# Attention units on a table of seven shared PSUM banks, in a new order, with extra matmuls only at entry and in the first units

**Profiler page.** The page is one execution under the profiler, slowest core; times in us unless marked ns, Lnnn a source line. Parts: engine busy times, 40 slices in busy tenths (PEclk is TensorE's granted clock), DMA queues, the critical chain, the costliest instruction groups (busy, mean ns, idle before and its releaser), DMA issues.

```text
span 1033.5 us, 15598 instructions
## 1 busy us (share of the span) xinstructions
PE 875.4 (85%) x5533; PEld 605.7 (59%) x5574; DVE 634.2 (61%) x1341; ACT 375.8 (36%) x596; POOL 272.4 (26%) x339
## 2 busy tenths in 40 slices
PE   5389968889869808888699999999998798896998
PEld 2367745445457604555677777777776444553665
DVE  7666576677754585344555555555555677777544
ACT  3122236666603322444132232322222276664000
POOL 6444201111143231002014444444441011113020
PEclk9999968999969958999689999999999699998799
DMA  7523100000321000000033535353430000002001
GB/s 199 117 74 107 56 1 3 4 4 3 81 57 31 11 0 1 3 2 33 1 97 114 145 109 140 107 140 107 140 107 21 1 3 3 4 3 65 20 1 41
DMA packets 21141, 55.70 MB, mean 54 GB/s; under 512 B 4434, under 2 KB 8618, under 8 KB 20774
## 3 DMA queue, kind: packets, MB, share of 16 engines
q1 hardware_dynamic: 21084, 54.94, 18.7%
HBM read 51.46 MB, written 2.90 MB: 53 GB/s over the span
## 4 chain that ended last, share of the span: by engine, by line
PE 73%; DVE 15%; issue 6%; ACT 3%; POOL 1%; DMA 1%; SPq 0%; ACTq 0%; DVEq 0%; POOLq 0%
PE ps L79 14%; PE ps L80 13%; PE ps L81 13%; PE ps L887 7%; PE ps L1024 6%; PE ps L970 4%; DVE mx L1555 3%; PE ps L925 2%; PE ps L903 2%; DVE bst L1326 2%; PE ps L739 1%; PE ps L1120 1%; PE ps L944 1%; DVE root L1341 1%; PE ps L990 1%
## 5 line engine op out<-in xcount | busy, mean ns | idle before, releaser
L1555 DVE TENSOR_REDUCE mx<-ps 128x2 f32<-128x512 f32 (+1 forms) x320 | 196.5, 659 | 113.3 <-PE ps L925 68.7
L1264 ACT ACTIVATE e<-ps 128x1024 f32<-128x1024 f32 (+1 forms) x160 | 156.2, 983 | 56.1 <-PE ps L970 36.0
L79 PE MATMUL ps<-zhl,wh 128*128 128x512 f32 x352 | 144.4, 410 | 0.0
L628 POOL TENSOR_TENSOR wh<-raw,one 128x768 fp32r<-128x768 f32 (+1 forms) x48 | 69.2, 1441 | 276.0 <-PE ps L81 255.7
L80 PE MATMUL ps<-zhl,wh 128*128 128x512 f32 x352 | 141.2, 401 | 0.0
L81 PE MATMUL ps<-zhl,wl 128*128 128x512 f32 x352 | 140.8, 400 | 0.0
L1220 ACT CAST qT<-e 128x512 fp32r<-128x512 f32 x96 | 59.5, 620 | 207.9 <-DVE e L1495 195.4
L1502 DVE TENSOR_TENSOR qT<-e,qT 128x512 fp32r<-128x512 f32 x96 | 86.5, 901 | 65.9 <-ACT qT L1220 64.5
L1483 DVE TENSOR_TENSOR e<-e,ps 128x512 f32<-128x512 f32 x80 | 55.0, 688 | 78.9 <-PE ps L81 78.9
L631 POOL TENSOR_TENSOR wl<-raw,wh 128x768 fp32r<-128x768 f32 (+1 forms) x48 | 97.9, 2039 | 3.8
L887 PE MATMUL ps<-mask_k,identb 128*128 128x512 bf16 x253 | 75.9, 416 | 26.1 <-DVE mx L1555 19.4
(11 more groups left out here) (187 smaller groups left out, 1309.9 us busy)
## 6 DMA issues: line engine op xcount, KB each, us to landing
qT<-wsc SPq DMA_DIRECT2D x38, 512.0 KB, 4.1
raw<-in_experts SPq DMA_DIRECT2D x40, 384.0 KB, 4.4
kbuf<-kst SPq DMA_DIRECT2D x8, 832.0 KB
raw<-in_experts SPq DMA_DIRECT2D x8, 256.0 KB, 3.4
raw<-in_experts SPq DMA_DIRECT2D x4, 512.0 KB, 3.7
kbuf<-kst SPq DMA_DIRECT2D x2, 800.0 KB
qT<-mT SPq DMA_DIRECT2D x80, 8.0 KB
x<-in_x SPq DMA_DIRECT2D x2, 512.0 KB, 4.7
```

The source lines that it names most:

```text
L79: pe.matmul(out, Lh, Rh, start=start and first, stop=False, skip_group_check=True)
L628: pool.tensor_tensor(wh[:, eb, 0:cols], raw[:, eb, 0:cols], one[:, :].broadcast_to([P, cols]), ALU.mult).then_inc(sem(f"f{L}_hi{eb}"), 1)
L1264: act.activation(dst, src, ACT.Exp, scale=hd.scale).then_inc(sem(f"a_e{half}"), 1)
L1555: dve.tensor_reduce(columns, rows, AX_X, ALU.max).then_inc(sem("a_max"), 1)
```

**Old kernel.**

- median of three runs: 1036.7 us (1035.61 to 1037.52)
- the profiled execution's own time: 1035.33 us
- its span in the trace: 1033.5 us
- granted TensorE clock, mean over the span: 0.927
- busy: PE, DVE, ACT, POOL: 875.4, 634.2, 375.8, 272.4 us
- the reductions of the maxima (320): 196.5 us of DVE
- the exponentials (160): 156.2 us of ACT
- the extra matmuls (253 recorded): 75.9 us of PE

**Task.**

```python
def _L3_xattn_ref(q, k, v):                  # layer 1 computes the same
    B, S, E = (2, 256, 256); QH, KVH = (32, 8); D = E // QH; G = QH // KVH
    b, s, _ = q.shape
    qh = q.reshape(b, s, KVH, G, D).transpose(0, 2, 3, 1, 4)
    kh = k.reshape(b, s, KVH, D).transpose(0, 2, 1, 3)
    vh = v.reshape(b, s, KVH, D).transpose(0, 2, 1, 3)
    scores = jnp.einsum('bkgsd,bktd->bkgst', qh, kh) * scale
    attn = jax.nn.softmax(scores, axis=-1) / DROPOUT
    out = jnp.einsum('bkgst,bktd->bkgsd', attn, vh)
    return out.transpose(0, 3, 1, 2, 4).reshape(b, s, E)
...
x = x + _L1_xattn_ref(_layernorm(x, axis=-1), ctx_512, ctx_512)
x = x + _L1_ffn_ref(...)
x = x + _L2_xattn_ref(_layernorm(x, axis=-1), ctx_512, ctx_512, q_norm_w, k_norm_w, w_out)   # causal
x = x + _L2_ffn_ref(...)
x = x + _L3_xattn_ref(_layernorm(x, axis=-1), ctx_512, ctx_512)
x = x + _L3_ffn_ref(...)
```

**Patch.** The transposed scores and the ring of a grouped layer share seven banks by a fixed table; a bank is free when its last reader has signalled. The units of a grouped layer are issued in two alternating orders. The extra matmuls stand ahead of the first turned queries (eight) and in the first six iterations of a layer (5, 5, 5, 5, 3, 3) and nowhere else. In the causal layer the ring keeps three banks, and each pair of score matmuls becomes one with twice the columns. ACT's and DVE's orders follow.

```diff
+ENTRY = 8
+EARLY = (5, 5, 5, 5, 3, 3)
+MAX_BANKS = ((2, 6, 2, 3), (6, 2, 3, 0))
+ST_BANKS = (0, 1, 4, 5)
+TB_BANK, MT_BANK, SUM_BANK = 5, 1, 4
+FIRST_BANKS = (2, 1)
+READ_ORDER = ((0, 1, 2, 3), (1, 3, 0, 2))
...
-        return ((s + 3) // 2,) if s % 2 and (s + 3) // 2 < 16 else ()
+        return (s // 2 + 1,) if s % 2 == 0 and 1 < s // 2 + 1 < 16 else ()
...
-    def take(self, key, signal, count, marked=True):
-        self.turns[key] = len(self.read)
-        self.read.append((signal, count))
+    def take(self, key, bank, signal, count, marked=True):
+
+        self.banks[key] = bank
+        self.earlier[key] = self.reader.pop(bank, None)
+        self.reader[bank] = (signal, count)
...
                 def to_rows(n, extra):
 
                     b, cp = divmod(n, 4)
+                    free(hd, ("tb", n))
+                    out = ps[:, hd.bank(("tb", n)), :]
+                    if n == 0:
+                        pe.wait_ge(sem("az"), hd.tile0 + 1)
+                    fill(out, extra)
                     if n % 4 == 0:
                         pe.wait_ge(sem("zz_hi"), hd.tile0 + 2 * b + 2)
...
-                    free(hd, ("tb", n))
-                    out = ps[:, hd.bank(("tb", n)), :]
-                    fill(out, extra)
...
-                    if U >= 1:
-                        pe.wait_ge(sem(f"a_e{half}"), hd.unit0 + U)
+                    for i in (2 * half, 2 * half + 1):
+                        free(hd, ("st", U, i))
...
-                    for i in (0, 1):
-                        for r in (0, 1):
-                            ins = pe.matmul(banks[r][:, i, :], kbuf[rows[r], k, b * S + tt * P:b * S + (tt + 1) * P],
-                                            qT[rows[r], b, 2 * k + i, tt * P:S], start=False, stop=i == 1,
-                                            skip_group_check=True)
+                    for r in (0, 1):
+                        ins = pe.matmul(banks[r], kbuf[rows[r], k, b * S + tt * P:b * S + (tt + 1) * P],
+                                        qT[rows[r], b, 2 * k:2 * k + 2, tt * P:S], start=False, stop=True,
+                                        skip_group_check=True)
...
                 for n in hd.tb_at(-1):
-                    to_rows(n, 4 if n else 0)
+                    to_rows(n, 0 if n else ENTRY)
                 for s in hd.iterations():
                     sU, vU = s - LAG, s - LAG - 1
-                    extra = 4 if not hd.causal or s < LAG else 2
-                    scores_in(sU, 0)
+                    extra = EARLY[s] if s < len(EARLY) else 0
+                    n, g = hd.step_at(s), hd.group_at(s)
                     if s < hd.units:
                         queries_in(s)
-                    maxima_in(s, 0)
-                    values(vU, 0)
-                    values(vU, 1)
-                    scores_in(sU, 1)
-                    maxima_in(s, 1)
-                    if hd.step_at(s) is not None:
-                        turn_max(hd.step_at(s), 0 if hd.tb_at(s) else extra)
-                    if hd.group_at(s) is not None:
-                        turn_sums(hd.group_at(s))
-                    for n in hd.tb_at(s):
-                        to_rows(n, extra)
+                    if hd.causal:
+                        scores_in(sU, 0)
+                        max_causal(s, 0)
+                        values(vU, 0)
+                        values(vU, 1)
+                        scores_in(sU, 1)
+                        max_causal(s, 1)
+                        if n is not None:
+                            turn_max(n, 0 if hd.tb_at(s) else extra)
+                        if g is not None:
+                            turn_sums(g)
+                        for k in hd.tb_at(s):
+                            to_rows(k, extra)
+                    elif s % 2 == 0:
+                        max_head(s, 0, extra)
+                        for k in hd.tb_at(s):
+                            to_rows(k, 0)
+                        if g is not None:
+                            turn_sums(g)
+                        max_head(s, 1)
+                        scores_in(sU, 0)
+                        max_head(s, 3)
+                        max_head(s, 2)
+                        scores_in(sU, 1)
+                        values(vU, 0)
+                        values(vU, 1)
+                    else:
+                        max_head(s, 0, extra)
+                        max_head(s, 3)
+                        max_head(s, 1)
+                        if n is not None:
+                            turn_max(n, 0)
+                        max_head(s, 2)
+                        scores_in(sU, 1)
+                        values(vU, 0)
+                        values(vU, 1)
+                        scores_in(sU, 0)
+                        if g is not None:
+                            turn_sums(g)
...
-                    for half in (0, 1):
+                    for half in (0, 1) if hd.causal or s % 2 == 0 else (1, 0):
...
-                    for chunk in range(hd.chunks):
+                    order = range(hd.chunks) if hd.causal else READ_ORDER[s % 2]
+                    maxima(s, order[0])
+                    if g is not None and not hd.causal:
+                        collect(g)
+                    for chunk in order[1:]:
                         maxima(s, chunk)
```

More of the change, by code:

```diff
@@ L121, in __init__ @@
         self.added0 = before.added0 + (0 if before.causal else before.groups) if before else 0
-        self.turns, self.marks, self.read = {}, {}, []
+        self.banks, self.earlier, self.marks, self.reader, self.turn = {}, {}, {}, {}, 0
         self.plan()
@@ L133, in tb_at @@
             return (s + 3,) if s + 3 < 16 else ()
-        return ((s + 3) // 2,) if s % 2 and (s + 3) // 2 < 16 else ()
+        return (s // 2 + 1,) if s % 2 == 0 and 1 < s // 2 + 1 < 16 else ()
     def step_at(self, s):
-        n = s // 2 - 1
-        return n if s % 2 == 0 and 0 <= n < self.steps else None
+        if self.causal:
+            n = s // 2 - 1 if s % 2 == 0 else -1
+        else:
+            n = s // 2 - 1 if s % 2 else -1
+        return n if 0 <= n < self.steps else None
     def group_at(self, s):
@@ L144, in group_at @@
             g = s - 6
+        elif s <= self.units:
+            g = (s - 8) // 2 if s % 2 == 0 else -1
         else:
@@ L147, in group_at, with out_at @@
         return g if 0 <= g < self.groups else None
+    def out_at(self, s):
+        if self.causal:
+            return self.group_at(s)
+        return (s - 6) // 2 if s % 2 == 0 and 0 <= (s - 6) // 2 < self.groups else None
     def late(self, n):
-        first = (0, 2) if self.causal else (2, 5)
+        first = (0, 2) if self.causal else (3, 8)
         return {first[0]: (4, 5), first[1]: (6, 7)}.get(n, ())
     def high_at(self, s):
-        first = {1: (4, 5), 5: (6, 7)} if self.causal else {5: (4,), 6: (5,), 12: (6,), 13: (7,)}
+        first = {1: (4, 5), 5: (6, 7)} if self.causal else {6: (4,), 7: (5,), 14: (6,), 15: (7,)}
@@ L157, in high_at, with oldest @@
         return first.get(s, ())
-    def take(self, key, signal, count, marked=True):
-        self.turns[key] = len(self.read)
-        self.read.append((signal, count))
+    def take(self, key, bank, signal, count, marked=True):
+        self.banks[key] = bank
+        self.earlier[key] = self.reader.pop(bank, None)
+        self.reader[bank] = (signal, count)
         if marked:
             self.marks[key] = len(self.marks) + 1
+    def oldest(self):
+        if self.causal:
+            self.turn += 1
+            return (self.turn - 1) % RING
+        return next(iter(self.reader))
@@ new lines, in take_max, with take_scores @@
+    def take_max(self, s, c):
+        if s < self.units:
+            at = c if self.causal else READ_ORDER[s % 2].index(c)
+            bank = self.oldest() if self.causal else MAX_BANKS[s % 2][c]
+            self.take(("max", s, c), bank, "a_max", self.chunk0 + s * self.chunks + at + 1)
+    def take_scores(self, s, half):
+        U = s - LAG
+        if 0 <= U < self.units:
+            for i in (2 * half, 2 * half + 1):
+                bank = ST_BANK + i if self.causal else ST_BANKS[i]
+                self.take(("st", U, i), bank, f"a_e{half}", self.unit0 + U + 1, False)
@@ new lines, in take_step, with take_sum, take_rows @@
+    def take_step(self, s):
+        if self.step_at(s) is not None:
+            self.take(("mT", self.step_at(s)), self.oldest() if self.causal else MT_BANK, "a_mT",
+                      self.step0 + self.step_at(s) + 1)
+    def take_sum(self, s):
+        g = self.group_at(s)
+        if g is not None:
+            self.take(("sum", g), self.oldest() if self.causal else SUM_BANK, "a_div", self.group0 + g + 1)
+    def take_rows(self, s):
+        for n in self.tb_at(s):
+            self.take(("tb", n), self.oldest() if self.causal else (FIRST_BANKS[n] if n < 2 else TB_BANK), "qT_ready",
+                      self.tb0 + n + 1)
@@ L165, in plan @@
```

(103 more changed lines are left out.)

**Outcome.** The edit saved 3.6% of the run time.

| | before | after |
|---|---|---|
| device time, median | 1036.46 us (1035.61 to 1037.52, four runs) | 1007.66 us (993.63 to 1013.09, four runs) |
| profiled execution: time, span | 1035.33, 1033.5 us | 1010.88, 1009.1 us |
| mean granted clock, profiled | 0.927 | 0.892 |

The ratio of after to before is 0.9638, with a 95% interval from 0.9548 to 0.9729: faster by about 3.6%. The ratio is taken over the runs at 993.63 and 1004.44 us (clocks 0.917 and 0.906) and leaves out the profiled run and the one at 1013.09 us, which had lower clocks (0.892 and 0.895).

A forecast was written before the change was run, and what follows sets the result against it. No engine was taken as full: PE and DVE alternate in grouped layers, with extra matmuls on the path. 1036.7 - 25 (pairs) - 2 (causal layer), some microseconds given back to bank waits: 1012 us, between 986 and 1035 us.

The forecast's parts named there:

- The pairs at full clock: Unit pairs of the two grouped layers: shorter pairs were to give 25 us in all.
- No engine is full, and PE and DVE alternate.: Grouped layers: PE, DVE and ACT busy 17.3, 14.1 and 13.7 of 20 us; DVE idles 1.41 us in one place.
- the extra matmuls stand on the path: Extra matmuls on PE: they hold 7% of the chain that ended last, about 72 us.
- the 188 removed: Extra matmuls taken out, 0.21 us each: worth about 40 us of PE's path, not all of it returning.
- A pair falls from 8.2 to about 7.3 us.: Grouped unit pair: some 1.7 us goes from PE, but DVE needs about 5.8 us, ACT 5.5, plus semaphore waits.
- About 14 pairs in each of two layers.: Grouped layers: the number of pairs over which the shorter pair was to give 25 us.
- At the start a microsecond or two, either way.: First units at 1.2 GHz: eight extra matmuls at entry and five instead of four per unit change little.
- The strongest way to the other side is the clock in the middle of a layer.: Idler PE could fall to 1.2 GHz mid-layer, doubling its roughly 5 us per pair; all slower outcomes together had chance 0.16.
- The 1060 us: Kernel time forecast near this value if the clock fell to 1.2 GHz in the middle of a layer.
- the prediction's counterargument: Against a mid-layer clock fall: the clock stayed at 1.00 with PE busy only 2.21 of 4 us.
- The causal layer gives about 2 us.: Causal layer: eight fewer extra matmuls, 42 to 34, and some score issue saved, about 2 us.

**Why the prediction was right.**

The prediction was 1012 us, between 986 and 1035 us; 1007.66 us was measured. The direction and the total came out, the total partly by luck, because terms that were wrong in opposite directions nearly cancelled. The pairs at full clock were to give 25 us; in the profiled executions some ten of them in each grouped layer, 1.79 us shorter each, are about 36 us. The causal layer was to give 2 us, and its segment gave 6.8. The start of a layer was to change by a microsecond or two; but the two grouped segments gained only 24.0 us in place of 36, and the last stage lost 6.4, so about 18 us went again, by this estimate to the clock at a layer's start and end. 36 + 6.8 - 18 is near the 24.4 us between the two spans.

**The main cause.** In the grouped layers a unit pair at full clock fell from 7.55 to 5.76 us. Neither half of the change does that alone: with the extra matmuls put back into the new banks and orders a pair took 7.20 us and the kernel 1030.64 us; with only the plan of extra matmuls changed, on the old banks and order, a pair again took 7.20 us and the kernel 1068.09 us. With the new orders on the old three ring banks PE waited 2.1 us per pair for DVE, and the kernel took 1133.51 us. The new order needs the seven banks, and together they take PE's waits away; only then does an extra matmul cost its whole time on the path, and only then does its removal pay: 0.35 us for eight of them in the old scheme, 1.44 us in the new. The old order on seven banks was not run, so how much the banks give without the new order is open.

**"No engine is full, and PE and DVE alternate."** Right. PE was busy 17.27 of 20 us before and 19.75 after, DVE 14.05 and 18.24. The size of the waits was read from an untypical place: the longest, 1.41 us of DVE, and PE's wait of 1.11 us for the split maxima lie at the end of the one pair of that stretch that took 9.17 us. From 230 to 250 us, with pairs of 7.55 us, PE was busy 18.41 of 20 us.

**That the extra matmuls stand on the path, and that the 188 removed are worth about 40 us of it.** Wrong for the kernel as it was. With only their plan changed a pair fell by 0.35 us, where eight at 0.21 us each would be 1.7 us, and the kernel became slower, 1068.09 us. It came true only together with the banks and the order, where eight cost 1.44 us, 0.18 us each. So the extra matmuls' 7% of the chain that ended last did not tell what removing that work alone would bring. The count was slightly low too: the trace before has 294 weight loads of extra matmuls, 124, 46 and 124 in the three layers, so 192 were removed.

**"A pair falls from 8.2 to about 7.3 us."** Wrong in size: 5.76 us. The prediction took DVE's own 5.8 us and put semaphore waits on top. There were almost none left: in the changed kernel DVE reduces three and then five banks without a pause, and in 50 us of layer 1 it waited 3.7 us for PE, where before it waited 14.0. PE's own stream set the pair: it was busy 19.75 of 20 us. The 8.2 us that the prediction started from was also high; most pairs took 7.55, and DVE's 14.05 of 20 us are then 5.3 us of a pair, not 5.8.

**"About 14 pairs in each of two layers."** Too many at full clock in the profiled execution, which had some ten in each grouped layer. The pairs ahead of these ran mostly at 1.2 GHz and took up to 9.24 us.

**"At the start a microsecond or two, either way."** This was the step that failed. In the profiled execution the clock stood at 0.50 from 147 to 190 us in layer 1, where before it was up at 163 us. It also fell earlier at the end of both grouped layers: from 900 to 910 us its mean was 0.53, 16 to 26 us ahead of layer 3's transposes, where before it was 1.00 up to 940 us, 17 us ahead of them. The last stage, untouched by the change, took 82.8 us in place of 76.4. With the extra matmuls put back into the new banks and orders it took 76.3 us, so this loss came with their removal from the end of the layer, a price that the prediction had no term for. By the mean clock, the time spent at half clock, 2 x (1 - mean clock) x span if only 0.5 and 1 occur, was 151 us before (0.927) and 218 us in the profiled execution after (0.892). In the fastest run of the changed kernel (991.8 us span, 0.917) it was 165 us, and that run was 43 us below the median of before. The last stage took 82.8 us also with five extra matmuls in each of the first twelve units, and none behind them, in an execution with a mean clock of 0.922. Over its four runs the changed kernel spread from 993.63 to 1013.09 us, and the mean clock from 0.892 to 0.917.

**"The strongest way to the other side is the clock in the middle of a layer."** The mechanism is real, though it did not hit the change's own warm stretch. (The 1060 us put on it counts, at 5 us each, about ten pairs.) With only the plan of extra matmuls changed, the clock fell from 860 to 876 us in layer 3 and stayed down from 964 to 1020 us; with the new order on three ring banks it swung through both grouped layers, between 0.50 and 0.84 in windows of 10 us. The changed kernel kept it through its warm stretch, with PE busy 19.75 of 20 us. The Trainium skill, page "TensorE: Matmul & The Clock Gate", section "Loop structure matters more than you think", says that the loop nest decides whether the matmuls stay warm. Here the order of work did not decide it alone: the same new order kept the clock on seven banks and lost it on three ring banks, with 2.1 us of waiting per pair. But the busy share of the profile does not tell the kernels apart, and so the prediction's counterargument, a stretch at 1.00 with PE busy 2.21 of 4 us, was no safeguard. The kernel before kept 1.00 with PE at 17.27 of 20 us, the one with only the new plan of extra matmuls lost it at 860 us behind 20 us at 18.01, and in the changed kernel the clock was at 0.50 from 170 to 174 us with PE busy 4.00 of 4 us. What brings the clock up or down in these stretches stays open.

**"The causal layer gives about 2 us."** The sign was right, the size too small: its segment, which holds layer 1's experts too, gained 6.8 us in the profiled executions. The prediction counted extra matmuls net over the layer, eight fewer (twelve by the trace: 46 before, 34 after). But the new plan adds them at the start and takes four from each later pair: with the merged matmuls kept and the extra ones put back the segment took 214.7 us, with the old matmuls and the new plan 210.1 us, with both 209.0 us, and before 215.8 us. So in these executions the plan is most of the gain there and the merged matmuls about 1 us.

**What to carry to other kernels.**

Whether work that is not needed costs anything depends on what its engine would do otherwise: here eight extra matmuls per pair cost 0.35 us while PE had waits, and 1.44 us once it had none. So test such removals together with the change that takes the waits away; each alone was worth little, or was a loss. Where the clock follows the work, look at the granted clock in the stages that the change does not touch, because a part of the gain can be lost there (6.4 us in the last stage here, which came back with the extra matmuls), and take several runs, because one run of such a kernel says little.

**What was unexpected of the hardware.**

- A PE that is busy without a gap in the profile can stay at 1.2 GHz for long: 10.00 of 10 us from 820 to 830 us in the changed kernel, and 56.00 of 56 us from 964 to 1020 us with only the plan of extra matmuls changed, both at 0.50.
- The clock can go up in the first extra matmuls of a layer and fall again: in the changed kernel it was at 0.80 and 1.00 from 800 to 808 us, behind and among extra matmuls, and at 0.55 from 808 to 812 us, when these had ended.
- Without any extra matmuls the causal attention ran at 0.50 from 400 to 480 us and its segment took 37 us more, while the grouped layers, with the same lack, came up to 1.00 without them, at about 183 and 842 us (one execution).
- Kernels that ran longer at half clock mostly spread more from run to run: 1034.62 to 1037.33 us in nine runs of the kernel before, 993.63 to 1013.09 us in four of the changed one, 1057.5 to 1095.04 us in four with only the plan of extra matmuls changed, where the mean clock went from 0.837 to 0.890. Not in strict order: without any extra matmuls four runs at 0.838 to 0.859 took 1018.74 to 1034.7 us.
